# Gathered tiles' edges loaded by each unit, comparison sets made ahead of one-hot pieces

### Which function is being tuned?

```python
# x: 12500 x 128; src, dst: 212500 indices, sorted by dst; edge_attr: 212500 x 16
e = relu(bn(edge_attr @ ee_w1 + ee_b1)) @ ee_w2 + ee_b2
h = x + segment_sum(e, dst, num_segments=N)
neigh = segment_sum(h[src], dst, num_segments=N)
z = relu(bn((h + neigh) @ mlp_w1 + mlp_b1))
z = relu(bn(z @ mlp_w2 + mlp_b2))
out = layernorm(x + z)
```

### What was edited?

The fetch stage handles only the 25 dense tiles of a unit (1325 rows in 11 pieces, two pieces a group, six groups, where there were 2173 rows in 17 pieces, four a group, five groups). A unit's near edges are no longer stored in a table: SyncE reads the unit's first edge from SBUF and loads 2048 sources and 2048 targets from the input arrays, and VectorE subtracts the unit's first node (`make_rel`). The row numbers of the first round are made, sent and taken back in the projection; those of a next round in the fetch stage's last group. The semaphores are cleared as one range. In a unit of VectorE's program, `match_set` stands ahead of the `make_onehot` calls. The first unit's products start set by set.

```diff
-TILES_OF = DENSE + GATHERED
+NEAR_EDGES = GATHERED * P
 ALIGN = 8
 LAST_ROW = -(-E // ALIGN)
-ROWS_ALL = UNITS * TILES_OF
-FETCH = 4
+ROWS_ALL = UNITS * DENSE
+FETCH = 2
 FETCHES = -(-ROWS_ALL // P)
-READY = 12
+READY = 10
...
+        def send_rows(engine, made, out):
+
+            engine.wait_ge(made, 1)
+            engine.dma_start(row_dram.rearrange("(u t) -> u t", t=DENSE), row_i[:]).then_inc(out, 16)
+
+        def take_rows(engine, out, taken):
+
+            whole = FETCHES - 1
+            engine.wait_ge(out, 16)
+            engine.dma_start(row_idx[:, 0:whole], row_dram[0:whole * P].rearrange("(j p) -> p j", p=P),
+                             allow_slow_non_contiguous=True).then_inc(taken, 16)
+            engine.dma_start(row_idx[0:ROWS_ALL - whole * P, whole:], row_dram[whole * P:].rearrange("(p o) -> p o", o=1)
+                             ).then_inc(taken, 16)
+
+        def make_rows(dve, made):
+
+            dve.tensor_scalar(row_i[:], next_rows[:], float(LAST_ROW), None, ALU.min).then_inc(made, 1)
...
+                send_rows(pool, row_made, rows_out)
+                take_rows(pool, rows_out, rows_in)
+                pool.wait_ge(summed_groups, 3)
+                pool.dma_start(near_dram.rearrange("(u o) -> u o", o=1), group_starts[:, DENSE:]).then_inc(edges_out, 16)
+                pool.wait_ge(edges_out, 16)
+                pool.dma_start(next_edges[:], near_dram.rearrange("(o u) -> o u", o=1)).then_inc(edges_in, 16)
+                pool.wait_ge(edges_in, 16)
+                pool.wait_ge(rows_in, 16 * 2)
...
-                    link(dve.tensor_scalar(starts_i, group_starts, unit_first, None, ALU.add))
-                    link(dve.tensor_scalar(needs_i, starts_i, 3, None, ALU.arith_shift_right))
-                    dve.tensor_copy(next_rows[:, 0:DENSE], needs_i[:, 0:DENSE])
-                    link(dve.tensor_copy(group_starts, needs_i))
-                    link(dve.tensor_scalar(next_rows[:, DENSE:], near_tiles, group_starts[:, DENSE:], None, ALU.add))
+                    dve.tensor_scalar(starts_i, group_starts, unit_first, None, ALU.add)
+                    link(dve.tensor_scalar(group_starts, group_starts, unit_first, None, ALU.add))
+                    link(dve.tensor_scalar(needs_i[:, 0:DENSE], starts_i[:, 0:DENSE], 3, None, ALU.arith_shift_right))
+                    dve.sem_inc(summed_groups, 1)
+                    link(dve.tensor_copy(next_rows[:], needs_i[:, 0:DENSE]))
+                    make_rows(dve, row_made)
...
-                    for s in unit_sems:
-                        pool.sem_clear(s)
+                    pool.dma_reset(round_sems)
+                    pool.sem_clear(round_sems)
...
-                    whole = FETCHES - 1
-                    sp.wait_ge(row_ready, 1)
-                    sp.dma_start(row_dram.rearrange("(u t) -> u t", t=TILES_OF), row_i).then_inc(rows_out, 16)
+                                     a["first_node"][:, first:last].broadcast_to([P, last - first])
+                                     ).then_inc(nodes_set[g % 2], 16)
+
                     first_nodes_in(0)
-                    sp.wait_ge(rows_out, 16)
-                    sp.dma_start(row_idx[:, 0:whole], row_dram[0:whole * P].rearrange("(j p) -> p j", p=P),
-                                 allow_slow_non_contiguous=True).then_inc(rows_in, 16)
-                    sp.dma_start(row_idx[0:rows_in_piece(whole), whole:], row_dram[whole * P:].rearrange("(p o) -> p o", o=1)
-                                 ).then_inc(rows_in, 16)
+                    send_rows(sp, next_made, next_out)
                     for g in range(FETCH_GROUPS):
+                        if g == FETCH_GROUPS - 1:
+                            for k in range(2):
+                                sp.wait_ge(edges_fetched[k], 16 * sum(len(pieces_of(j)) for j in range(k, FETCH_GROUPS, 2)))
+                            take_rows(sp, next_out, next_in)
                         if g + 1 < FETCH_GROUPS:
                             first_nodes_in(g + 1)
                         first, last = units_of(g)
-                        sp.wait_ge(copied, g + 1)
-                        sp.dma_start(idx_dram[:, first * GATHERED:last * GATHERED],
-                                     idx_all[:, first:last, :].rearrange("p u c -> p (u c)")).then_inc(stored, 16)
-                        sp.dma_start(rel_dram[:, first * GATHERED:last * GATHERED],
-                                     rel_all[:, first:last, :].rearrange("p u c -> p (u c)")).then_inc(stored, 16)
                         sp.wait_ge(keyed, g + 1)
                         sp.wait_ge(valued, g + 1)
                         sp.dma_start(dense_dram[:, first * PARTS_OF:last * PARTS_OF],
                                      dense_all[:, first:last, :].rearrange("p u c -> p (u c)")).then_inc(stored, 16)
-                    sp.wait_ge(stored, 16 * 3 * FETCH_GROUPS)
+                    sp.wait_ge(stored, 16 * FETCH_GROUPS)
+                    sp.wait_ge(next_in, 16 * 2)
...
-                        act.copy(idx_all[:, first:last, :], by_unit[0])
-                        act.copy(rel_all[:, first:last, :], by_unit[1]).then_inc(copied, 1)
...
-                    link(dve.tensor_scalar(row_i, next_rows[:], float(LAST_ROW), None, ALU.min))
-                    dve.tensor_scalar(next_rows[:, 0:DENSE], next_rows[:, 0:DENSE], float(P // ALIGN), None, ALU.add)
-                    dve.tensor_scalar(next_rows[:, DENSE:], next_rows[:, DENSE:], float(GATHERED * P // ALIGN), None, ALU.add)
+                    dve.tensor_scalar(edge_from[:], next_edges[:], float(E), None, ALU.min)
+                    link(dve.tensor_scalar(next_rows[:], next_rows[:], float(P // ALIGN), None, ALU.add))
+                    link(dve.tensor_scalar(next_edges[:], next_edges[:], float(NEAR_EDGES), None, ALU.add))
+                    make_rows(dve, next_made)
...
-                        sp.dma_start(idx[:, v, :], idx_dram[:, bass.ds(s * GATHERED, GATHERED)]).then_inc(idx_in[v], 16)
-                        wait(sp, near_made, (s - 1) * PIECES)
-                        sp.dma_start(rel_now[:, v, :], rel_dram[:, bass.ds(s * GATHERED, GATHERED)]).then_inc(rel_in[v], 16)
+                        at = sp.value_load(edge_from[0:1, bass.ds(s, 1)], min_val=0, max_val=E)
+                        sp.dma_start(idx[:, v, :], a["sources"][bass.ds(at, NEAR_EDGES)].rearrange("(p t) -> p t", t=GATHERED)
+                                     ).then_inc(idx_in[v], 16)
+                        wait(sp, rel_made, s - 1)
+                        sp.dma_start(targets[:, v, :], a["targets"][bass.ds(at, NEAR_EDGES)].rearrange(
+                            "(p t) -> p t", t=GATHERED)).then_inc(targets_in[v], 16)
...
-                        if c == 0:
+                        if c == 0 and not opening:
                             pe.wait_ge(matched, (s + 1) * SETS)
                         wait(pe, list_kept, kept + 3)
                         pe.sem_inc(opened, 1)
                         for k in range(SETS):
+                            if c == 0 and opening:
+                                pe.wait_ge(matched, k + 1)
+                                pe.sem_inc(opened, 1)
...
+                    def make_rel(turn, v):
+                        n = turn * 2 + v
+                        dve.wait_ge(targets_in[v], 16 * (turn + 1))
+                        dve.wait_ge(first_set, n + 1)
+                        dve.tensor_scalar(rel_now[:, v, :], targets[:, v, :], near_first, None, ALU.subtract
+                                          ).then_inc(rel_made, 1)
+
                     def make_onehot(turn, v, q):
                         n = turn * 2 + v
                         if q == 0:
-                            dve.wait_ge(rel_in[v], 16 * (turn + 1))
+                            dve.wait_ge(rel_made, n + 1)
+                            dve.tensor_scalar(near_first, near_first, float(UNIT), None, ALU.add).then_inc(first_set, 1)
...
                             if c == 3 and not opening:
                                 add_dense(s - 1, 1 - v)
+                            if not last:
+                                match_set(*after, c)
                             if c < len(LISTS) - 1 and not opening:
                                 for q in range(PIECES_AT[c + 1], PIECES_AT[c + 2]):
                                     make_onehot(*before, q)
+                            if c == len(LISTS) - 2:
+                                make_rel(turn, v)
                             if c == len(LISTS) - 1:
                                 for q in range(PIECES_AT[1]):
                                     make_onehot(turn, v, q)
-                            if not last:
-                                match_set(*after, c)
```

More of the change, by code:

```diff
@@ L94 @@
 NEAR_AT = SUM_AT + -(-UNITS * UNIT // 32) * 32
-ARENA = 52832
+ARENA = 52840
 WORDS_AT = P
```

(90 more changed lines are left out.)

1 line of the change is left out of this document (removed).

### Where does the old version spend its time?

The page is one execution under the profiler, slowest core; times in us unless marked ns, Lnnn a source line. Parts: engine busy times, 40 slices in busy tenths (PEclk is TensorE's granted clock), DMA queues, the critical chain, the costliest instruction groups (busy, mean ns, idle before and its releaser), DMA issues. The chain is left out here.

```text
span 2034.2 us, 57924 instructions
## 1 busy us (share of the span) xinstructions
PE 1777.3 (87%) x18791; PEld 1689.7 (83%) x18791; DVE 1481.9 (73%) x3178; ACT 1028.9 (51%) x3069; POOL 1342.9 (66%) x1326
## 2 busy tenths in 40 slices
PE   7699999999995319989989989989989989989876
PEld 7699999999992119989989989989989989989725
DVE  4499999999995466766766767767767767767476
ACT  0122222222222226666666666666666666666576
POOL 4388888888880045676766766767677767767405
PEclk9799999999997759999999999999999999999988
DMA  9433333333326742333333333333333333333206
GB/s 251 116 104 103 103 105 106 105 106 104 103 83 172 228 130 77 98 101 98 100 99 99 100 101 96 101 100 98 98 101 100 102 96 100 101 97 100 69 21 232
DMA packets 144068, 223.99 MB, mean 110 GB/s; under 512 B 50411, under 2 KB 92527, under 8 KB 143978
## 3 DMA queue, kind: packets, MB, share of 16 engines
q0 software_dynamic: 41904, 113.70, 19.1%
q1 hardware_dynamic: 99441, 109.17, 18.7%
q10 hardware_dynamic: 2689, 0.70, 0.2%
HBM read 201.31 MB, written 22.16 MB: 110 GB/s over the span
## 5 line engine op out<-in xcount | busy, mean ns | idle before, releaser
L1046 POOL DMA_INDIRECT near_rounded<-h_scratch,near x848 | 802.3, 946 | 375.5 <-issue 232.5
L1157 ACT CAST near_rounded<-ps 128x250 fp32r<-128x250 f32 (+1 forms) x2650 | 764.9, 388 | 397.9 <-PE ps L1066 244.1
L1087 PE MATMUL ps<-h_split,near_rounded 128*128 128x256 f32 x5194 | 725.9, 286 | 0.5 <-ACT near_rounded L1157 0.5
L1087 PEld LDWEIGHTS ps<-h_split,near_rounded 128*128 128x128 f32 x5194 | 652.7, 189 | 0.9 <-ACT near_rounded L1157 0.9
L1185 DVE TENSOR_SCALAR near<-ps,near 128x123 int32<-128x123 f32 x1325 | 437.6, 397 | 1.7 <-DMA near<-dense_scratch 1.5
L1066 PE MATMUL ps<-near 128*128 128x100 fp8e4 (+1 forms) x6625 | 333.4, 207 | 110.2 <-DVE near L1187 109.9
L1197 DVE TENSOR_TENSOR near_rounded<-ps,near 128x224 fp32r<-128x224 f32 x424 | 163.7, 387 | 349.7 <-PE ps L1099 349.7
L597 PE MATMUL ps<-edge 128*128 128x96 f32 x3328 | 414.6, 278 | 0.0
L1066 PEld LDWEIGHTS ps<-near 128*128 128x128 fp8e4 x6625 | 306.2, 98 | 126.1 <-issue 119.7
L597 PEld LDWEIGHTS ps<-edge 128*128 128x128 f32 x3328 | 389.2, 192 | 0.0
L539 ACT ACTIVATE early<-early 128x512 fp32r<-128x512 f32 x208 | 145.1, 720 | 385.2 <-DMA early<-in_edges_t 364.9
(11 more groups left out here) (168 smaller groups left out, 949.1 us busy)
## 6 DMA issues: line engine op xcount, KB each, us to landing
early<-in_edges_t SPq DMA_DIRECT2D x416, 128.0 KB, 2.6
near_rounded<-h_scratch,near POOLq DMA_INDIRECT x848
edge<-in_edges SPq DMA_DIRECT2D x26, 512.0 KB, 5.2
h_scratch<-h_split SPq DMA_DIRECT2D x24, 512.0 KB, 3.4
edge<-in_x_t SPq DMA_DIRECT2D x24, 256.0 KB, 3.5
late<-in_x_t SPq DMA_DIRECT2D x24, 256.0 KB, 3.7
out<-late SPq DMA_DIRECT2D x24, 256.0 KB, 2.8
near<-dense_scratch SPq DMA_DIRECT2D x53, 37.5 KB
```

What stands on the lines that cost most here:

```text
L1046: pool.indirect_dma_start(near_rows[:, t, :].bitcast(F32), None, h_dram, bass.IndirectOffsetOnAxis(ap=idx[:, v, t:t + 1], axis=0)).then_in ...
L1087: mm = pe.matmul(dense_sums[v], counts[half][:, j - first - half * HALF, :], h_split[:, j * ROW:(j + 1) * ROW], start=(opening and j == 0) ...
L1157: act.copy(counts[half][:, 0:blocks, k * SET * SLOTS:(k + 1) * SET * SLOTS].rearrange("p b (t w) -> p b t w", w=SLOTS), ps[:, LIST_BANKS[k ...
```

### What were the times without the change?

| | before |
|---|---|
| median of 3 runs | 2036.4 us (2033.24 to 2041.13) |
| profiled execution, device time | 2036.03 us |
| profiled execution, span | 2034.2 us |
| TensorE busy | 1777.3 us (87%) |
| VectorE busy | 1481.9 us (73%) |
| ScalarE busy | 1028.9 us (51%) |
| GpSimd busy | 1342.9 us (66%) |

### What did the forecast say?

TensorE paces the units at 19.9 us without its wait, GpSimd's gathers come next at 20.0 us, so 20.1 us a unit was expected. Sum: 2036.4 - 81 (units) - 11 (stage ahead) + 1 (projection) = 1945 us, range 1930 to 1963.

### Did it help?

New time over old: 0.9539, so faster.

The changed kernel takes 1942.9 us (median of 4 runs, 1941.9 to 1944.8) beside 2036.8 us of the kernel before: a ratio of 0.9539, with a 95% interval of 0.9519 to 0.9559. The profiled execution's span went from 2034.2 to 1940.2 us.

A forecast was written before the change was run, and what follows sets the result against it.

The forecast's parts named there:

- the units: Stage of 53 units: starts 20.1 us apart instead of 21.68, 1.55 us from each of about 52, 81 us less.
- the stage ahead of them: Stage between projection and units: 11 us less as a whole.
- the projection: Projection: added transfers are off the path, at most 2 us; entered as +1 in the sum.
- TensorE's 1.78 us wait at the head of each unit: Unit heads: TensorE waits for VectorE's last comparison set; moved ahead, it starts some 2.5 us sooner and the wait goes.
- The next bound: Units: GpSimd's 16 gathers take 20.0 us, TensorE alone 19.9 us; 81 us won, not the 92 of all waits.
- their tie to the units: Units: the gathers' order is tied to the units; 20.1 us a unit expected, beside 20.0 us of gathers.
- the row numbers' round trip: Stage ahead of the units: making and reading back row numbers, 6.4 us of pure latency, is lost.
- the shorter first group: Stage ahead of the units: it waits for two gathers, not four, before it first turns; no separate size.
- six groups instead of five: Stage ahead of the units: one group more, each a chain over four engines, set against the gain; no separate size.
- The step that missed: Projection: the added transfers were called off the path, costing at most 2 us.
- The loads by each unit: Units: their own loads of indices and targets lie a unit ahead and cost nothing.
- the feared rival: Units: later one-hot pieces stop TensorE 0.5 us in each of five lists, costing 132 us, ending at 2066; slower 0.03.

### Why was the prediction right, and where it was off?

The forecast was 1945 us, 1930 to 1963, faster with a chance of 0.95; 1942.9 us was measured. Its terms were off by more than its sum, and their errors cancelled, which is luck: the units gave 5.8 us more than forecast and the stage ahead of them 2.8 us more, while the projection took 3.6 us more and the edge stage, which the change leaves alone, 1.8 us more.

**Main cause of the measured gain.** It is the order of VectorE's program in a unit. With VectorE's comparison set (for TensorE's next lists) behind its one-hot pieces (for the sums of gathered rows) again, and all else changed, the kernel takes 2028.9 us; with the set moved ahead in the kernel before, and nothing else changed, it takes 1952.9 us instead of 2036.8. The stage of the units falls by 84.8 us by the order alone and by 86.8 us with everything. The forecast read this from TensorE's 1.78 us wait at the head of each unit, and from the last set standing behind a one-hot piece that itself waited for TensorE. That step held; the set was to start some 2.5 us sooner, and against TensorE's product that the one-hot piece waits for it starts 3.5 us sooner (1204.71 against 1207.50, before 1215.51 against 1214.77).

**The next bound.** The forecast said that not the whole wait would be won, because GpSimd's 16 gathers at one every 1.25 us take 20.0 us where TensorE needs 19.9. Right (TensorE's own pace was 19.8): with 15 gathers in a unit the kernel takes 1933.5 us and the stage 1069.5 us instead of 1083.1. The way it acts was put wrongly. The forecast had the units start 20.1 us apart throughout. In fact TensorE's units were 19.76 us apart for some forty units and GpSimd fell behind, at 20.05 us, within the slack of a unit between a gather and its use; when the slack was gone, the last ten units ran at 20.05 us, and the rest came due as 10.4 us of waits in the last unit. Ten times 0.29 us and 10.4 us are 13.3 us, and the stage with 15 gathers, in which TensorE kept its pace to the end, was 13.7 us shorter. The sum is that of the slower engine either way. The term was set at 81 us and measured 86.8 us: the forecast had put some 0.1 us a unit on top of the gathers for their tie to the units, and there is none; 52 x (21.68 - 20.05) = 84.8 us. It also had a slip of its own, since 21.68 - 20.1 is 1.58 us and not 1.55, 82 us and not 81. Another 1.3 us came in the opening, from the first load of the units to GpSimd's first gather of the second one (36.9 us, now 35.6).

**Between projection and units.** The forecast was 11 us less, measured 13.8 us less. It had the 6.4 us of the row numbers' round trip (5.6 us measured) and the shorter first group (3.4 us). It set six groups instead of five against the gain, but the groups behind the first took 2.3 us less. It missed the 2.5 us between the projection's last copy and the stage's first operation: GpSimd cleared 47 semaphores one by one there, from 699.6 to 702.6, and clears them as one range in 0.31 us now.

**The step that missed.** The transfers added to the projection, by which GpSimd sends the row numbers and the units' first edges to DRAM and reads them back, were called off the path, at most 2 us, and entered as 1 us. The projection grew from 81.9 to 86.5 us. No engine but GpSimd waits for these transfers themselves; they delay the loads that VectorE does wait for. One load of `x_t`, the projection's input, took 8.1 us to land, and VectorE stood for 5.47 us; its waits for `x_t` in the projection rose from 18.4 to 24.4 us. The part of the projection behind the point where VectorE writes the number of rounds, close behind the issue of the first added transfer, took 53.4 us before, 58.8 us with the change, 56.1 us with the row numbers' transfers held until the projection's end and 54.1 us with those of the first edges held too (one profile each; three profiles of the changed projection gave 58.8 to 60.2 us). While they ran, the DMA engines' busy share was 1.07 and they moved 135 GB/s, where they had moved 300 GB/s at a share of 0.96; for a full share that is 126 GB/s instead of 312, and it was 186 with the row numbers held back and 300 with both. The Trainium skill says in "Trainium Kernel Development and Optimization", Key Constraints, that transfers issued from SyncE, ScalarE and GpSimd run on the same 16 DMA engines and interleave; by that rule a transfer on another queue is not out of the way, and the trace agrees, with its 8.1 us. "DMA: Bandwidth & Descriptors" of the Trainium skill, Why small descriptors are slow, says that each packet carries a fixed overhead. In this trace that alone does not make the loss: GpSimd's 112 small packets took 7.6% of the engines' time from 645 to 650 us, and it was SyncE's packets beside and behind them that lasted longer. Why they did stays open.

**The loads by each unit, and the feared rival.** Each unit's own loads of sources and targets cost nothing that shows: in mid-stage nobody waits for them. VectorE waits seven times for a unit's table of dense edges, 7.2 us in all, and eight times, 7.9 us, with the order alone changed; TensorE does not wait for it in either. The strongest way to a slower kernel was that later one-hot pieces would stop TensorE in every list. From 750 to 1800 us the changed kernel has no wait of TensorE for a one-hot piece.

**What scatters.** The edge stage ahead of the change ended 1.8 us later in the changed kernel's profiled execution. It is scatter between executions as far as the profiles show: with the same code up to there, the projection began at 613.5 us in the changed kernel with the row numbers held back and at 615.1 us in the changed kernel itself. Over the seven profiles it began between 613.3 and 615.6 us.

### What carries over to other kernels?

When an engine's program order puts work that another engine needs next behind work that waits for that other engine, swap them first: here it was two lines and 85 us of the 94. Before counting a wait as won, compute the next engine's period (here 16 x 1.25 us), and look for its debt in the last iterations too: the steady state shows no wait while the slack lasts. A transfer off the path is not free if a load on the path runs beside it; look at how much slower that load lands, not at the bytes or the busy share of the small transfer.

### What did the runs show of the hardware?

A write of 53 words of four bytes from 53 partitions to DRAM, issued by GpSimd, kept the read behind it waiting for 6.4 us in the middle of the changed kernel's projection and for 9.5 us when it stood behind the last stores of `h`. "DMA: Bandwidth & Descriptors" of the Trainium skill, Anatomy of one DMA, gives about 2.0 us as the fixed cost of one transfer on this path; these runs measured three to five times that, both times beside SyncE's loads or stores, and the measurement decides here.

GpSimd's issue of a gather was very even. It took 946 ns in the mean in the kernel before, with VectorE busy for 70% of the stretch from 750 to 1800 us, and 948 ns in the changed kernel, with VectorE busy for 78%; with its pause of 0.30 us the changed kernel had one every 1.2529 us, over 831 of them.
